# First expert stage with tokens on partitions, gates applied to each expert's output, and other queue orders around it

## The chip, the cores and the metric

One Trainium2 chip with 8 cores (two dies of four). Every core runs the same program on its own 4 of 32 batches, with no exchange between them. The time is device microseconds of the slowest core.

## What is computed

Two layers of a gated cross-attention model, each an attention over a context and an expert layer, all added to `x` (32 x 128 x 128 over all cores) through tanh gates. The part that the change touches is the expert layer of the first layer, after its router:

```
gate = sum over the top 2 of softmax(cont @ Wr + br), normalised          (tokens, 8)
h = relu(einsum('tm,emh->eth', cont, W1) + b1)                            8 experts, 64 -> 128
y = einsum('eth,ehm->etm', h, W2) + b2                                    128 -> 64
expert_out = einsum('etm,te->tm', y, gate)
spikes_moe = sigmoid(expert_out @ W_c2s + b_c2s)
decoded = spikes_moe @ W_dec + b_dec                                      then a layer norm
x = x + tanh(g_ffn[0]) * layernorm(decoded)
```

Behind it come the second layer's attention, `x = x + tanh(g_xattn[1]) * attention(norm(x), context)`, and its expert layer: 8 gated experts and a shared one with SiLU, 24 chunks of 128 hidden features.

## The kernel before

A core's 4 batches of 128 tokens form two groups of two (`G = 2`, `NB = 2`, `GT = 256` tokens). The program is written out per engine: five instruction queues (`block.tensor`, `block.vector`, `block.scalar`, `block.gpsimd`, `block.sync`), each run in its written order, with semaphores between them. Nothing is reordered by a scheduler, so the order of the work is the order of the calls in each block.

The stages are: attention of layer 1 over 16 units of four heads; the first expert layer for group 0; its tail (spikes, decoding, norm); the same front for group 1; the second layer's attention for group 0 mixed with group 1's experts; then `up(n)` and `down(n)` over 48 chunks (2 groups of 24) of the second expert layer, with group 1's tail and its attention mixed in.

An expert of the first layer is a chain over four engines. Its number `n` is 0 to 7 for group 0 and 8 to 15 for group 1. `hidden(n)` (PE, L1470 and L1471) makes features by tokens, 128x256, in one of two banks. `relu(n)` (ScalarE, L731) adds the bias. `spread_gate0(n)` (PE, L1482) multiplies the turned gates `gt0` by the selection matrix `sel0`, so that the expert's gate of each token stands on all 128 partitions. `gated0(n)` (VectorE, L1000) multiplies the two, and `expert_out(n)` (PE, L1498) adds the product with W2 to `bank_y`, features by tokens, over `expert_bias(g)`, the b2 term (L1492, L1493):

```
nc.vector.tensor_tensor(hp[:, n % 3, :], bank_g[n % 2][:, 0:GT], r[:, n % 2, :], ALU.mult)
nc.tensor.matmul(bank_y[:, 0:GT], we2[:, e * 2 * M0:(e + 1) * 2 * M0], hp[:, n % 3, :], ...)
```

So all of it needs the router's gates first. `tail_high(g)` (ScalarE, L738) and `tail_low(g)` (VectorE, L1005) split the sum into `ys`, for `tail_spikes(g)` (PE, L1505 and L1506), `tail_tanh`, `tail_decode` and the norm `d_norm` (VectorE L110, L114, L1014; POOL L125, L128), which `tail_add(g)` (VectorE, L1023) adds to `x`.

Three other things share these queues. `front_input_low(g)` (VectorE, L988) makes the low part of the stage's input `cs` for `hidden`. The weights of the second expert layer come through a ring of 8 buffers in pieces, numbered by `small = 3`: `piece_high_(i)` on ScalarE (L693) rounds a piece and `piece_low_(i)` on POOL (L600) makes the rest, 128x768 each; the first two small pieces have their rest made on VectorE (L1170). SyncE loads a ring buffer again only after the rest of the piece in it was made. `keep_warm(bank, n)` (PE, L1342) issues n matmuls of zeros. ScalarE loads its table for SiLU (L884) between `relu(10)` and `relu(11)`.

The second layer's attention for group 0: `a_rows` (VectorE, L133), `a_turn` (PE, L139), `a_turned_rows` (ScalarE, L144), `a_queries` (PE L1535, ScalarE L760), `a_scores` (PE, L1544), `a_shift` (VectorE L1040, L1044), `a_exps` (ScalarE, L772), `a_turn_weights` (PE, L1558), `a_turned` (ScalarE, L778), `a_attend` (PE, L1565), `a_totals` and `a_residual` (VectorE L1073 to L1084), then `b_norm_`, `b_rows`, `b_turn`, `b_high` (ScalarE L144, L148), `b_low` (VectorE, L152), and `up(0)` (PE, L305 to L307).

## Time and profile before

| what | value |
|---|---|
| time, median of 3 runs (lowest, highest) | 142.36 us (142.29, 142.41) |
| the profiled execution's own time | 142.32 us |
| its span on the slowest core (all cores) | 140.5 us (139.9 to 140.5) |
| granted TensorE clock, mean of each core | 0.998 to 1.000 |
| busy, share of the span: PE, PEld, DVE, ACT, POOL | 93%, 80%, 74%, 51%, 37% |
| chain that ended last, shares: PE, DVE, issue, ACT, POOL | 74%, 12%, 5%, 4%, 2% |

PE is the tensor engine's matmul part and PEld its weight loads, DVE is VectorE, ACT is ScalarE, POOL is GpSimd. Times in rows are microseconds from the start of the span. A row of the timeline gives start, length, engine, line, operation, output and inputs by name, shapes, how many instructions it merges, and in brackets how long the engine was idle before it and who released it. Merged rows of matmuls overlap in time. A float32 matmul leaves two records.

### The profile page before, as it was taken

Reading aid. Unit: us, or ns where it says so; the run is one execution under the profiler, and the core shown is the slowest. Engines: PE = TensorE matmul, PEld = TensorE weight load, DVE = VectorE, ACT = ScalarE, POOL = GpSimd, SP = SyncE. Lnnn points to the kernel's source line nnn. Section 1 sums busy time; section 2 is a strip of 40 time slices with the busy share of each in tenths; the row PEclk is TensorE's granted clock in tenths of the full one; section 3 lists DMA queues with packets and bytes.
Section 4 is the critical chain, followed back from the end, with each engine's and each line's share of the span. In section 5 each row is a group of like instructions: output and inputs, shape, how many; then the busy total and the mean of one; then the engine's idle time right before and its main releaser. Section 6 shows DMA issues by size and latency. Waiting matters only on the chain.

```text
span 140.5 us, 3066 instructions; the slowest of 8 cores (139.9 to 140.5 us)
## 1 busy us (share of the span) xinstructions
PE 131.0 (93%) x1013; PEld 112.5 (80%) x1013; DVE 104.6 (74%) x345; ACT 71.6 (51%) x169; POOL 51.8 (37%) x63
## 2 busy tenths in 40 slices
PE   6986999998998999898999999979999999999992
PEld 2464778887784888545798999979999999999992
DVE  0489999989889761685878798699869757766673
ACT  3053799887765795625855753432333433332330
POOL 8506688688170979622750257200200000000000
PEclk9999999999999999999999999999999999999999
DMA  3768996000024299000000000000000010000001
GB/s 122 169 175 193 269 314 249 0 0 7 0 45 178 69 290 245 26 0 2 5 0 0 0 0 5 0 5 0 5 0 0 5 37 0 0 7 0 0 0 37
DMA packets 4929, 8.64 MB, mean 61 GB/s; under 512 B 655, under 2 KB 2704, under 8 KB 4896
## 3 DMA queue, kind: packets, MB, share of 16 engines
q1 hardware_dynamic: 4690, 8.10, 20.2%
q0 software_dynamic: 80, 0.29, 0.7%
q8 instruction: 8, 0.13, 0.4%
q10 hardware_dynamic: 144, 0.07, 0.2%
q14 instruction: 7, 0.06, 0.1%
HBM read 8.19 MB, written 0.26 MB: 60 GB/s over the span
## 4 chain that ended last, share of the span: by engine, by line
PE 74%; DVE 12%; issue 5%; ACT 4%; POOL 2%; DVEq 0%; POOLq 0%; ACTq 0%
PE bank L1643 14%; PE bank L305 8%; PE bank L306 8%; PE bank L307 8%; PE bank L1342 5%; PE bank L1353 5%; PE bank L1498 5%; PE bank L1364 3%; DVE a_ss L942 2%; DVE a_mx L936 2%; PE bank L1482 2%; PE bank L139 1%; PE bank L1622 1%; PE bank L1523 1%; PE bank L1470 1%
## 5 line engine op out<-in xcount | busy, mean ns | idle before, releaser
L794 ACT ACTIVATE si<-bank 128x256 f32<-128x256 f32 x48 | 18.5, 385 | 32.3 <-PE bank L307 32.3
L1643 PE MATMUL bank<-l_w,gated 128*128 128x128 f32 x192 | 28.6, 274 | 0.0
L1115 DVE TENSOR_TENSOR gated<-bank,si 128x256 f32<-128x256 f32 x48 | 20.1, 419 | 6.9 <-ACT si L794 6.1
L1643 PEld LDWEIGHTS bank<-l_w,gated 128*128 128x128 f32 x192 | 25.1, 190 | 0.0
L305 PE MATMUL bank<-xh,w1l 128*128 128x256 f32 x48 | 17.9, 373 | 0.0
L595 POOL TENSOR_TENSOR a_p<-a_p 77x512 f16<-77x512 f32 x13 | 14.9, 1153 | 3.7 <-ACT a_p L685 3.3
L1342 PE MATMUL bank<-idle 128*128 128x512 bf16 x37 | 12.8, 461 | 1.2 <-DVE idle L1179 1.2
L306 PE MATMUL bank<-xl,w1h 128*128 128x256 f32 x48 | 13.6, 282 | 0.0
L307 PE MATMUL bank<-xh,w1h 128*128 128x256 f32 x48 | 13.5, 281 | 0.0
L307 PE MATMUL bank<-xh,w2h 128*128 128x256 f32 x48 | 13.4, 278 | 0.0
L306 PE MATMUL bank<-xl,w2h 128*128 128x256 f32 x48 | 13.4, 278 | 0.0
L305 PE MATMUL bank<-xh,w2l 128*128 128x256 f32 x48 | 13.4, 278 | 0.0
L1353 PE MATMUL bank<-a_kb,a_qz 128*128 128x308 f32 x32 | 11.7, 452 | 1.3 <-DVE a_qz L1163 1.1
L682 ACT ACTIVATE a_p<-bank 77x512 f32<-77x512 f32 x16 | 9.5, 594 | 2.9 <-PE bank L1364 2.6
L600 POOL TENSOR_TENSOR w1l<-ring,w1h 128x768 fp32r<-128x768 f32 x4 | 7.3, 1832 | 9.5 <-DVE router_parts L289 7.0
L1125 DVE TENSOR_TENSOR gated<-bank,gated 128x256 f32<-128x256 f32 x16 | 6.7, 420 | 5.0 <-PE bank L1622 5.0
L1142 DVE SCALAR_TENSOR_TENSOR x<-bank,l_gx,x 128x128 f32<-128x128 f32 x32 | 9.6, 341 | 1.1 <-PE bank L1643 0.5
L1364 PEld LDWEIGHTS bank<-const,a_ss 128*77 128x77 f32 x64 | 7.9, 147 | 2.7 <-DVE a_ss L942 0.5
L1364 PE MATMUL bank<-const,a_ss 128*77 128x128 f32 x64 | 9.7, 273 | 0.4 <-ACT a_p L685 0.4
L685 ACT ACTIVATE a_p<-bank 77x512 f16<-77x512 f32 x16 | 9.4, 588 | 0.0
L306 PEld LDWEIGHTS bank<-xl,w1h 128*128 128x128 f32 x48 | 9.2, 192 | 0.1
L1498 PE MATMUL bank<-gated,we 128*128 128x256 f32 x32 | 9.3, 384 | 0.0
(215 smaller groups left out, 314.1 us busy)
## 6 DMA issues: line engine op xcount, KB each, us to landing
ring<-in_w SPq DMA_DIRECT2D x8, 384.0 KB, 9.6
l_w<-in_w SPq DMA_DIRECT2D x4, 384.0 KB, 7.9
wf<-in_wf SPq DMA_DIRECT2D x1, 526.5 KB, 4.4
ring<-in_ws SPq DMA_DIRECT2D x2, 256.0 KB, 6.3
we<-in_ws SPq DMA_DIRECT2D x1, 512.0 KB, 7.8
a_wa<-in_wa SPq DMA_DIRECT2D x3, 128.0 KB, 4.1
wl<-in_wl SPq DMA_DIRECT2D x1, 265.0 KB, 4.6
x<-in_x SPq DMA_DIRECT2D x1, 256.0 KB, 3.0
```

The costliest lines, as they stand in the source:

```text
L305: nc.tensor.matmul(out, w_low, m_high, start=start, stop=False)
L306: nc.tensor.matmul(out, w_high, m_low, start=False, stop=False)
L307: return nc.tensor.matmul(out, w_high, m_high, start=False, stop=stop)
L595: nc.gpsimd.tensor_tensor(p2[:, u % 4, :], p32[:, u % 2, :], p1[:, u % 4, :], ALU.subtract)\
L794: nc.scalar.activation(si[:, n % 2, :], bank_h1[n % 2][:, 0:GT], ACT.Silu).then_inc(si_ready.sem, 1)
L1115: nc.vector.tensor_tensor(out, bank_h2[n % 2][:, 0:GT], si[:, n % 2, :], ALU.mult)\
L1142: nc.vector.scalar_tensor_tensor(out=x[:, b, :], in0=sum_at(k, t), scalar=tg[:, 3:4] if e is None else gx[:, g, t, e:e + 1], in1=x[:, b, : ...
L1342: nc.tensor.matmul(bank[:, :], idle[:, 0:128], idle[:, :], start=True, stop=True)
L1353: nc.tensor.matmul(bank_s[u % 2][:, 0:NQ * S].rearrange("t (j s) -> t j s", j=NQ), qz[:, c, b * T:(b + 1) * T], kb[:, :, b, :], start=True ...
L1364: last = nc.tensor.transpose(bank_t[u % 2][0:S, j * T:(j + 1) * T], ss[:, u % 3, j, :], ident)
L1498: nc.tensor.matmul(bank_y[:, 0:GT], we2[:, e * 2 * M0:(e + 1) * 2 * M0], hp[:, n % 3, :], start=False, stop=e == E0 - 1).then_inc(y_made.s ...
L1643: made = nc.tensor.matmul(sum_at(k, t), ag[:, n % 4, t * T:(t + 1) * T], w3[:, c * 128:(c + 1) * 128], start=first and (final or t == 0), ...
```

## The change

The experts' second product is made with tokens on partitions: the stationary operand is the relu's output for 128 tokens, the moving one is W2's 64 columns, and the output, 128 tokens by 64 features, goes to one of three banks (`bank_e`). The gate is then one number per partition, and `add_expert(n)` on VectorE multiplies each expert's output by it and adds it to `acc`, for each of the two batches apart; the last expert writes the sum twice side by side (`acc_twice`). `expert_sum(g)` on PE adds b2 times the gates and turns the two sums into `bank_y`. `spread_gate0`, `gated0`, `sel0`, its memset and its DMA go. The relus have three buffers instead of two, and neither `hidden`, `relu` nor `expert_out` of the first experts waits for the gates.

The order is changed in every queue. On VectorE `front_input_low(0)` stands ahead of `front_logits(0)`; `residual0(B - 1)` and `front_norm(1)` come behind the third addition; three pieces (`small + 1` to `small + 3`) have their rest made on VectorE behind `tail_low(0)` instead of on POOL. On ScalarE the relus of group 0 stand around the router's exponential, those of group 1 between the attention's steps, the pieces behind the relus, and the table load behind the last relu. On PE the experts' products stand between the steps of the attention, and there are fewer `keep_warm` calls in group 1.

```diff
-        bank_z, bank_g, bank_y, bank_c = banks[0:2], banks[2:4], banks[4], banks[5]
+        bank_z, bank_e, bank_y, bank_c = banks[0:2], (banks[2], banks[3], banks[5]), banks[4], banks[5]
...
-                nc.gpsimd.memset(sel0[:, :].bitcast(F32), 0.0).then_inc(sel0_zeroed.sem, 1)
...
-                pool.wait_ge(sel0_zeroed.sem, 1)
-                nc.gpsimd.dma_start(sel0[0:2 * E0, :], sel0_d.bitcast(F32R)).then_inc(sel0_in.sem, 16)
...
-                pool.wait_ge(c_ready.sem, 1)
+                pool.wait_ge(router0.steps.sem, router0.steps.upto(0))
...
-                for i in range(small + 1, small + 4):
-                    piece_low_(i)
                 d_norm.pool_inverse(nc, pool, 0, exponent)
...
                 def relu(n):
                     act.wait_ge(z_made.sem, n + 1)
-                    if n >= 2:
-                        act.wait_ge(hp_ready.sem, n - 1)
-                    nc.scalar.activation(r[:, n % 2, :], bank_z[n % 2][:, 0:GT], ACT.Relu, bias=wcol("b1", n % E0, 1))\
+                    if n >= 3:
+                        act.wait_ge(y_made.sem, n - 2)
+                    nc.scalar.activation(r[:, n % 3, :], bank_z[n % 2][:, 0:GT], ACT.Relu, bias=wcol("b1", n % E0, 1))\
                         .then_inc(r_ready.sem, 1)
...
+                def add_expert(n):
+                    g, e = divmod(n, E0)
+                    if e == 0:
+                        dve.wait_ge(router0.steps.sem, router0.steps.upto(g, 7))
+                    dve.wait_ge(y_made.sem, n + 1)
+                    for t in range(NB):
+                        made, gate = bank_e[n % 3][:, t * M0:(t + 1) * M0], router0.d[:, t, e:e + 1]
+                        if e == 0:
+                            last = nc.vector.tensor_scalar(acc[:, t, :], made, gate, None, ALU.mult)
+                        else:
...
+                            dve.wait_ge(y_summed.sem, y_summed.upto(g, NB * (e - 1) + t + 1))
+                            last = nc.vector.scalar_tensor_tensor(out=out, in0=made, scalar=gate, in1=so_far,
+                                                                  op0=ALU.mult, op1=ALU.add)
+                        last.then_inc(y_summed.sem, 1)
...
+                front_input_low(0)
                 front_logits(0)
                 output_divide(B - 1)
                 router0.vector_gates(nc, dve, 0)
-                front_input_low(0)
-                residual0(B - 1)
-                front_norm(1)
                 for e in range(E0):
-                    gated0(e)
-                    if e == 4:
+                    add_expert(e)
+                    if e == 2:
+                        residual0(B - 1)
+                        front_norm(1)
+                    if e == 5:
                         front_rows(1)
                 tail_low(0)
+                for i in range(small + 1, small + 4):
+                    piece_low_by_vector(i)
...
+                def expert_out(n):
...
+                    else:
+                        pe.wait_ge(y_summed.sem, NB * (n - 2))
+                    pe.wait_ge(r_ready.sem, n + 1)
+                    for t in range(NB):
+                        last = nc.tensor.matmul(bank_e[n % 3][:, t * M0:(t + 1) * M0], r[:, n % 3, t * T:(t + 1) * T],
+                                                we2[:, e * 2 * M0:e * 2 * M0 + M0], start=True, stop=True)
+                    last.then_inc(y_made.sem, 1)
+
+                def expert_sum(g):
...
+                    pe.wait_ge(y_summed.sem, y_summed.upto(g))
+                    for t in range(NB):
+                        last = nc.tensor.matmul(bank_y[:, t * T:(t + 1) * T], acc_twice[:, g, t, :], ident, start=False, stop=t == NB - 1,
...
+                    last.then_inc(sum_turned.sem, 1)
```

How the queues stand now is shown at three places. The first is PE behind the turn of the attention's rows of group 0 (`l_a_xn`), before and then in the change. `idle` is the warming matmul, `cs` by `wsl` and `wsh` is `hidden`, `l_a_xt` by `wl` makes the queries, `kt` by `l_qt` the scores, and `we` by `gated` is an expert's second product (`gated` here holds the relus).

```order
L139 MATMUL bank<-const,l_a_xn 128x128 [waits a_norm_rows,dn_ready]
L139 MATMUL bank<-const,l_a_xn 128x128 [waits a_norm_rows]
L1342 MATMUL bank<-idle 128x512
L1535 MATMUL bank<-l_a_xt,wl 128x256 [waits a_norm_full]
L1342 MATMUL bank<-idle 128x512 x2
L1544 MATMUL bank<-kt,l_qt 128x77 [waits q1_ready]
L1544 MATMUL bank<-kt,l_qt 128x77
L1342 MATMUL bank<-idle 128x512
L295 MATMUL bank<-const,router_parts 128x128 [waits router0_steps]
L295 MATMUL bank<-const,router_parts 128x128
L1342 MATMUL bank<-idle 128x512
L1482 MATMUL bank<-gt,sel 128x256 [waits hp_ready,router0_ready]
```

```order
L139 MATMUL bank<-const,l_a_xn 128x128 [waits a_norm_rows,dn_ready]
L139 MATMUL bank<-const,l_a_xn 128x128 [waits a_norm_rows]
L1488 MATMUL bank<-cs,wsl 128x256 [waits r_ready]
L1489 MATMUL bank<-cs,wsh 128x256
L1504 MATMUL bank<-we,gated 128x64 [waits r_ready,y_summed]
L1504 MATMUL bank<-we,gated 128x64
L1558 MATMUL bank<-l_a_xt,wl 128x256 [waits a_norm_full]
L1488 MATMUL bank<-cs,wsl 128x256 [waits r_ready]
L1489 MATMUL bank<-cs,wsh 128x256
L1504 MATMUL bank<-we,gated 128x64 [waits r_ready,y_summed]
L1504 MATMUL bank<-we,gated 128x64
L1488 MATMUL bank<-cs,wsl 128x256 [waits r_ready]
```

Between the turn and the scores there were three warming matmuls; now `hidden` of three experts and two second products stand there, each waiting for a relu.

The second place is ScalarE over the same stretch, before and then in the change; `L144` is the copy of the attention's turned rows, and `gated<-bank,wf` (before: `si<-bank,wf`) is a relu.

```order
L144 COPY l_a_xt<-bank 128x256 [waits ot_ready,p2_ready,a_norm_turned,x_done,w_done]
L760 ACTIVATE l_qt<-bank,bqs 128x256 [waits small_ready,q1_made]
L731 ACTIVATE si<-bank,wf 128x256 [waits hp_ready,z_made] x2
L300 CAST gt<-bank 128x256 [waits router0_turned]
L772 ACTIVATE l_ex<-l_ss 128x154 [waits ss1_ready]
L778 COPY l_pt<-bank 77x256 [waits p_turned]
L731 ACTIVATE si<-bank,wf 128x256 [waits hp_ready,z_made]
L884 ACT_TABLE_LOAD
```

```order
L144 COPY l_a_xt<-bank 128x256 [waits ot_ready,p2_ready,a_norm_turned,x_done,w_done]
L726 ACTIVATE gated<-bank,wf 128x256 [waits y_made,z_made]
L755 ACTIVATE l_qt<-bank,bqs 128x256 [waits small_ready,q1_made]
L726 ACTIVATE gated<-bank,wf 128x256 [waits y_made,z_made] x3
L300 CAST gt<-bank 128x256 [waits router0_turned]
L767 ACTIVATE l_ex<-l_ss 128x154 [waits ss1_ready]
L726 ACTIVATE gated<-bank,wf 128x256 [waits y_made,z_made]
L773 COPY l_pt<-bank 77x256 [waits p_turned]
L726 ACTIVATE gated<-bank,wf 128x256 [waits y_made,z_made]
L888 ACT_TABLE_LOAD
L888 ACTIVATE table<-tg 128x1
L688 CAST w2h<-ring 128x768 [waits piece_in_0]
```

One relu now stands between the copy and the scaling of the queries, three behind that, and the table load and a weight piece have moved behind the last relu, ahead of the copy for the second norm (`l_x`).

The third place is VectorE at the end of group 0's experts, before and then in the change.

```order
L133 TENSOR_SCALAR f_xn<-x,f_norm_mv,f_norm_work 128x128
L1000 TENSOR_TENSOR gated<-bank,si 128x256 [waits y_made,g_made,r_ready] x3
L1005 TENSOR_TENSOR ys<-bank,ys 64x256 [waits ys_high]
L110 BN_STATS d_norm_stats<-bank 128x6 [waits d_made]
L110 BN_STATS d_norm_stats<-bank 128x6
L114 BN_AGGR d_norm_mv<-d_norm_stats 128x2 [waits d_norm_steps] x2
L1014 SCALAR_TENSOR_TENSOR dn<-bank,d_norm_mv,gl 128x128 [waits d_norm_steps,gl_ready] x2
L1023 SCALAR_TENSOR_TENSOR x<-dn,d_norm_work,x 128x128 [waits f_bias,dn_ready,d_norm_steps]
L1023 SCALAR_TENSOR_TENSOR x<-dn,d_norm_work,x 128x128
```

```order
L1013 SCALAR_TENSOR_TENSOR acc<-bank,router_d,acc 128x64 [waits y_summed,y_made]
L1013 SCALAR_TENSOR_TENSOR acc<-bank,router_d,acc 128x64 [waits y_summed]
L1013 SCALAR_TENSOR_TENSOR acc_twice<-bank,router_d,acc 128x128 [waits y_summed,y_made]
L1013 SCALAR_TENSOR_TENSOR acc_twice<-bank,router_d,acc 128x128 [waits y_summed]
L1019 TENSOR_TENSOR ys<-bank,ys 64x256 [waits ys_high]
L1184 TENSOR_TENSOR w2l<-ring,w2h 128x768 [waits piece_low,piece_high]
L1184 TENSOR_TENSOR w1l<-ring,w1h 128x768 [waits piece_low,piece_high]
L1184 TENSOR_TENSOR w2l<-ring,w2h 128x768 [waits piece_low,piece_high]
L110 BN_STATS d_norm_stats<-bank 128x6 [waits d_made]
L110 BN_STATS d_norm_stats<-bank 128x6
L114 BN_AGGR d_norm_mv<-d_norm_stats 128x2 [waits d_norm_steps] x2
```

The low part of `ys` is followed by three pieces of 128x768 that stood on POOL, and the low part of `cs` for group 1 has moved ahead of the addition to `x`.

## Rows read from the trace of the kernel before

**Rows 1.** Stretches: length, busy us of PE, PEld, DVE, ACT, POOL, clock, DMA.
```profile
61.00:66.00 5.00, 4.30 (x22) 2.13 (x22) 3.41 (x16) 2.35 (x7) 1.11 (x2) 1.00 0.00 2
...
98.00:137.00 39.00, 39.00 (x342) 39.00 (x342) 28.13 (x89) 13.14 (x36) 0.90 (x2) 1.00 0.02 5
```

**Rows 2.** Chain that ended last, two products on PE: start us, us, what.
```profile
50.74 0.43 PE bank L1498 x2
...
89.23 0.40 PE bank L1544 x4
```

**Rows 3.** Timeline behind group 0's router: start us, us, engine, line, operation, [idle].
```profile
45.13 0.42 DVE L988 TENSOR_TENSOR cs<-c,cs 64x256 fp32r<-64x256 f32 x1
...
45.64 1.01 POOL L600 TENSOR_TENSOR wsl<-ring,wsh 128x384 fp32r<-128x384 f32 x1 [3.44 <-DVE cs L988]
...
46.38 0.30 DVE L114 BATCH_NORM_AGGREGATE f_norm_mv<-f_norm_stats 128x2 f32<-128x6 f32 x2
```

**Rows 4.** Timeline, end of group 0's experts, and two transposes on PE earlier.
```profile
36.08 0.59 PE L139 MATMUL bank<-const,f_xn 128*128 128x128 f32 x2
...
50.22 0.59 DVE L133 TENSOR_SCALAR f_xn<-x,f_norm_mv,f_norm_work 128x128 f32<-128x128 f32 x2
...
53.57 0.43 DVE L1005 TENSOR_TENSOR ys<-bank,ys 64x256 fp32r<-64x256 f32 x1 [1.20 <-ACT ys L738]
```

**Rows 5.** Timeline, two weight pieces on DVE, and group 0's decoded norm.
```profile
39.24 1.48 DVE L1170 TENSOR_TENSOR wsl<-ring,wsh 128x512 fp32r<-128x512 f32 x2
...
55.82 1.82 POOL L600 TENSOR_TENSOR w2l<-ring,w2h 128x768 fp32r<-128x768 f32 x1
...
56.59 0.49 DVE L110 BATCH_NORM_STATS2 d_norm_stats<-bank 128x6 f32<-128x128 f32 x2 [2.59 <-PE bank L1523]
...
57.12 0.25 DVE L114 BATCH_NORM_AGGREGATE d_norm_mv<-d_norm_stats 128x2 f32<-128x6 f32 x2
...
58.74 0.62 DVE L1023 SCALAR_TENSOR_TENSOR x<-dn,d_norm_work,x 128x128 f32<-128x128 f32 x2 [0.73 <-POOL d_norm_work L128]
```

**Rows 6.** Timeline, attention of layer 1 for group 0.
```profile
61.51 0.60 DVE L133 TENSOR_SCALAR l_a_xn<-x,a_norm_mv,a_norm_work 128x128 f32<-128x128 f32 x2
...
62.62 0.37 ACT L144 COPY l_a_xt<-bank 128x256 f32<-128x256 f32 x1 [0.92 <-PE bank L139]
...
64.30 0.67 PE L1544 MATMUL bank<-kt,l_qt 128*128 128x77 f32 x4
...
65.01 0.32 DVE L1040 TENSOR_REDUCE top<-bank 128x2 f32<-128x154 f32 x1 [0.80 <-PE bank L1544]
...
66.62 0.37 ACT L778 COPY l_pt<-bank 77x256 f32<-77x256 f32 x1 [0.57 <-PE bank L1558]
...
66.89 0.47 ACT L731 ACTIVATE si<-bank,wf 128x256 f32<-128x256 f32 x1
...
67.38 1.28 ACT L884 ACT_TABLE_LOAD   x1
...
67.80 0.61 DVE L1084 SCALAR_TENSOR_TENSOR x<-bank,tot,x 128x128 f32<-128x128 f32 x2
```

**Rows 7.** Timeline, from the second layer's norm to group 1's spikes.
```profile
70.46 0.60 DVE L133 TENSOR_SCALAR l_b_xn<-x,b_norm_mv,b_norm_work 128x128 f32<-128x128 f32 x2 [0.63 <-POOL b_norm_work L128]
...
71.86 0.36 ACT L144 COPY l_x<-bank 128x256 f32<-128x256 f32 x1
...
72.53 0.42 DVE L152 TENSOR_TENSOR xl<-bank,xh 128x256 fp32r<-128x256 f32 x1
...
73.93 0.38 ACT L794 ACTIVATE si<-bank 128x256 f32<-128x256 f32 x1 [0.92 <-PE bank L307]
...
76.04 0.39 PE L1505 MATMUL bank<-ys,wsl 128*128 128x256 f32 x1 [0.23 <-DVE ys L1005]
```

**Rows 8.** Timeline of DVE, a pair of 128-column accumulations and what follows it.
```profile
81.70 0.59 DVE L1142 SCALAR_TENSOR_TENSOR x<-bank,l_gx,x 128x128 f32<-128x128 f32 x2
82.22 0.41 DVE L1115 TENSOR_TENSOR gated<-bank,si 128x256 f32<-128x256 f32 x1
```

More of the change, by code:

```diff
@@ L367, in build @@
         small_in = signal("small_in", 32)
-        wf_in, wl_in, sel0_in, sel1_in = (signal(f"{n}_in", 16) for n in ("wf", "wl", "sel0", "sel1"))
+        wf_in, wl_in, sel1_in = (signal(f"{n}_in", 16) for n in ("wf", "wl", "sel1"))
         we2_in = signal("we2_in", 16)
@@ L404, in build @@
         c_made, c_full, c_high, c_ready, l_made = (signal(n) for n in ("c_made", "c_full", "c_high", "c_ready", "l_made"))
-        z_made, g_made, r_ready, hp_ready, y_made = (
-            signal(n, E0) for n in ("z_made", "g_made", "r_ready", "hp_ready", "y_made"))
+        z_made, r_ready, y_made = (signal(n, E0) for n in ("z_made", "r_ready", "y_made"))
+        y_summed, sum_turned = signal("y_summed", E0 * NB), signal("sum_turned")
+        acc, acc_twice = sb("acc", [T, NB, M0]), sb("acc_twice", [T, G, NB, 2 * M0])
         ys_high, ys_ready, m_made, d_made = (signal(n) for n in ("ys_high", "ys_ready", "m_made", "d_made"))
@@ L871, in _ @@
                 piece_high_(small + 4)
-                piece_high_(small + 5)
+                relu(E0)
+                relu(E0 + 1)
                 router0.scalar_exp(nc, act, 1)
@@ L875, in _ @@
                 a_turned_rows(0)
+                relu(E0 + 2)
                 a_queries(0)
-                relu(E0)
-                relu(E0 + 1)
+                relu(E0 + 3)
+                relu(E0 + 4)
+                relu(E0 + 5)
                 front_keep(1)
                 a_exps(0)
+                relu(E0 + 6)
                 a_turned(0)
-                relu(E0 + 2)
+                relu(E0 + 7)
                 nc.scalar.activation(table[:, :], tg[:, 0:1], ACT.Silu)
-                for e in range(3, E0 - 1):
-                    relu(E0 + e)
+                piece_high_(small + 5)
                 b_high(0)
-                relu(2 * E0 - 1)
                 for n in range(G * CH):
@@ L1261, in _ @@
                 router0.vector_gates(nc, dve, 1)
+                for e in range(3):
+                    add_expert(E0 + e)
                 a_shift(0)
[L1263 removed]
+                add_expert(E0 + 3)
                 a_totals(0)
[L1265 removed]
+                add_expert(E0 + 4)
+                add_expert(E0 + 5)
                 a_residual(0)
                 b_norm_(0)
[L1268 to L1269 removed]
+                for e in range(6, E0):
+                    add_expert(E0 + e)
                 b_rows(0)
[L1271 to L1272 removed]
                 b_low(0)
[L1274 removed]
                 b_logits(0)
@@ L1493, in expert_bias @@
-                    nc.tensor.matmul(bank_y[:, 0:GT], high, gt0[:, g, :], start=False, stop=False)
-                def expert_out(n):
-                    g, e = divmod(n, E0)
-                    pe.wait_ge(hp_ready.sem, n + 1)
-                    nc.tensor.matmul(bank_y[:, 0:GT], we2[:, e * 2 * M0:(e + 1) * 2 * M0], hp[:, n % 3, :], start=False,
-                                     stop=e == E0 - 1).then_inc(y_made.sem, 1)
+                    nc.tensor.matmul(bank_y[:, 0:GT], low, gt0[:, g, :], start=True, stop=False, skip_group_check=True)
@@ L1716, in _ @@
                 values()
+                hidden(0)
+                keep_warm(bank_y, 1)
+                hidden(1)
+                keep_warm(bank_y, 1)
+                expert_out(0)
+                hidden(2)
                 out_turn(B - 1)
-                keep_warm(bank_t[0], 2)
+                expert_out(1)
+                hidden(3)
                 out_project(B - 1)
-                keep_warm(bank_t[0], 2)
+                expert_out(2)
+                hidden(4)
+                keep_warm(bank_y, 1)
                 front_gates(0)
-                hidden(0)
-                hidden(1)
-                spread_gate0(0)
-                spread_gate0(1)
-                expert_bias(0)
-                for e in range(2, E0):
-                    hidden(e)
-                    spread_gate0(e)
-                    expert_out(e - 2)
-                for n in range(E0 - 2, E0):
-                    expert_out(n)
+                for e in range(3, E0):
+                    expert_out(e)
+                    if e + 2 < E0:
+                        hidden(e + 2)
                 front_turn(1)
+                expert_sum(0)
                 tail_decode_rows(0)
```

115 lines of the change are left out of this document (52 added, 63 removed).

## The prediction, made before the change was run

> **What bounds the kernel now.** I read the stretches first. In the second expert layer, from 98 to 137 us, PE is busy for the whole 39.00 us, while from 61 to 66 it is busy for 4.30 of 5.00 [rows 1]. The edit touches nothing in the PE-bound part, so it can gain only by letting that part start earlier, or by taking PE work out of its head. The chain of waits gives the prices of two products on PE in a filled queue: 0.43 us for an expert's second product (two records) and 0.40 for two products with 77 columns (four records) [rows 2]. The timelines then show what the head waits for. Group 0's experts wait for the router, the low part of `cs` starting at 45.13 only behind the gates [rows 3]. Group 0's spikes need `ys` at 53.57 [rows 4]. From there one serial path of norm, attention and norm runs to group 1's spikes at 76.04 [rows 5 to 7]. I count the whole effect at that last point, since from there the two programs have the same order.
>
> The profiled execution took 142.32 us, 0.04 below the median of the runs, 142.36. The sum is made against 142.32.
>
> **Part 1, group 0's experts.** `front_input_low(0)` moves ahead of the logits. It lasts 0.42, about 0.34 of it before the next operation starts, so the router is 0.34 later and the sums can start at 45.13 + 0.34 = 45.47 [rows 3]. By then hidden products, relus and second products run beside the router.
>
> An addition is now 128x64. A pair of 128-column additions starts at 81.70 and the next operation at 82.22, so one takes 0.26 of the queue and, from the pair's 0.59, lasts some 0.33 [rows 8]. The 0.42 of a 256-column product against these gives about 1 ns a column, so 64 columns less are 0.065 less: 0.195 each, 0.40 a pair as an estimate. The bounds are 0.52 a pair (as 128 columns), and 0.55 if each waits for the end of the one before (0.33 - 0.065, twice, with a little for the signal). I take 0.40 because the pair shown has waits too. An expert's last pair writes 128 columns: 0.52 + 0.08 to its end = 0.60.
>
> Six pairs, 2.40, with the residual and moments in between (45.55 to 46.68, 1.13 [rows 3]) end at 49.0, and some 0.5 of waits for experts 2, 4 and 5 on PE makes 49.5. DVE must then wait anyway: POOL's queue, two pieces, a DMA issue and the inverse, starts 0.13 earlier than 45.64, so the rows that were at 50.22 are at 50.09 [rows 3, 4]. Behind them come 0.52 for the rows, 0.40 and 0.60: sums are done at 51.61. The two transposes that turn them cost 0.59 from an idle PE, as at 36.08 [rows 4], then the copy's 0.40 and two signals of 0.04. The low part of `ys` starts at 52.67 instead of 53.57: **-0.90**. The removed memset and DMA of `sel0` are early on POOL, which then waits for ScalarE; they count nothing, and at most 0.1 if they disturbed something there.
>
> **Part 2, three pieces from POOL to DVE.** Two 128x512 pieces took 1.48, that is 0.69 each and 0.78 apart [rows 5]; 256 columns more add 0.27 as an estimate. Three then take 1.05 + 1.05 + 0.96 = 3.06 and run from 53.10 to 56.16. The cover was the 2.59 us in which DVE idled ahead of 56.59 [rows 5]. With the spikes 0.90 earlier the moments could start at 55.69, so the pieces give back 0.47: **-0.43** is left. POOL gains: its last piece ended at 57.64, 0.27 behind the moments' 57.37 [rows 5]. I take 0.20 of that (between 0 and 0.27), so the addition at 58.74 comes at 58.11 and the attention's rows at 61.51 - 0.63 = 60.88: **-0.63**.
>
> **Part 3, group 1's experts between the attention's steps.** This is the step that costs. PE now has `expert_out(10)` ahead of `a_queries`, and `expert_out(11)` ahead of `a_scores`. Each waits for a relu that stands on ScalarE behind the attention's own copy. Count from the rows' start. The copy starts at +1.11 and a relu follows a copy after 0.27 and lasts 0.47 [rows 6]: +1.85. The expert's product costs 0.67 from an idle PE, as the scores do [rows 6], the queries 0.43 more [rows 2]; with 0.04 for a signal they are made at +2.99. The scaling starts at +3.03; the relu behind it, 0.37 later (0.47 less the same overlap of 0.10), ends at +3.87. Another product is made at +4.58, `hidden(13)` 0.23, the scores 0.40 [rows 2]: +5.21, and DVE's maximum starts at +5.25. It was 65.01 - 61.51 = +3.50 [rows 6]. The loss is **1.75**; between 1.1 (products at 0.35 even from an idle PE) and 2.2.
>
> From the maximum to the residual it was 2.79 [rows 6]. The additions 11 to 13 and the totals (1.20 + 0.77) fit after the maximum and shift (0.67) in 2.64, so this stays. The residual comes at 60.88 + 5.25 + 2.79 = 68.92, after 67.80. Behind it POOL is free (its piece no longer ends after the moments, -0.14) and PE has only warming matmuls ahead of `b_turn` (-0.29: from the rows at 70.46 to the copy at 71.86 it took 1.40, against 1.11 in the other norm [rows 6, 7]). That copy comes at 72.55: **+0.69**. ScalarE's table load, 1.28 [rows 6], and a weight piece of some 0.8 now stand between the last relu, near 68.9, and that copy; they end by 71.3. Their cover is the norm, with 1.2 to spare. If it were gone, all of this would lie on the path.
>
> **Part 4, the head of the PE-bound part.** `up(0)` can start when DVE's low part is done, at 72.95 + 0.69 = 73.64, and SiLU at some 74.35, after 73.93. But the two products of 0.43 that came behind `up(0)` are gone, and `ys` no longer waits for them. ScalarE does SiLU, the router's exponential and `ys` (from about 74.75), DVE the product and the low part (75.15 to 75.58), and the spikes start near 75.62 instead of 76.04 [rows 7]: **-0.42**. PE idles 0.6 here.
>
> **Sum:** 142.32 - 0.42 = **141.9 us**. PE's total work falls by more (16 gate products), but it falls where PE was waiting.
>
> **Rivals.**
> 1. Slower: each addition starts only when the one before it in `acc` has ended, 0.55 a pair. Group 0 then gets 0.9 more in six pairs, 0.5 of it covered, and 0.3 in the last two; 0.7 eats what part 1 brings and the decoded norm is about 0.2 late. In group 1 the three additions in the residual's window cost 0.45 with 0.15 covered, 0.3. That is 142.9. It decides from 0.48 a pair. The pair in rows 8, started 0.26 apart while lasting 0.33, speaks against it. The Trainium skill, "VectorE: DVE Perf Modes", section "The DRAIN you can't avoid", says that the next operation does not start until the pipe has emptied; by that rule this rival would hold. The 0.26 is against it. Chance 0.12.
> 2. Slower: the granted clock falls to its 1.2 GHz level in group 1, where ten warming matmuls are gone ahead of the residual and PE works for about 5 of 8 us. Some 3 us of PE work on the path doubles, in part: 144. The clock stayed at 1.00 in all stretches shown, with 4.30 of 5 us busy [rows 1]. The Trainium skill, "TensorE: Matmul & The Clock Gate", section "Part 1: The HAM clock gate (the "warmup" mystery)", says that an idle engine falls back to half rate. No row here shows a fall. Chance 0.06.
> 3. No change: part 3 costs 2.1, or the spikes stay behind DVE's queue of router steps, and 0.3 to 0.5 more is lost: 142.3. For it: four engines hand over to each other here, and each signal that I miss costs 0.04 to 0.1. Chance 0.22.
> 4. Faster than forecast: products behind an idle PE cost 0.35, not 0.67, and part 3 costs 1.1: 141.2. Chance 0.22.
> 5. The coupling of part 3 doesn't bind at all, as the relus come early: 140.3. The order of the queues speaks against it. Chance 0.04.
>
> **How the numbers follow.** The forecast, 141.9, has the remaining 0.34, its own range being 141.6 to 142.1. A difference of 0.2%, 0.28 us, is about what a measurement can tell from none. Faster: 0.34 less a tail of 0.04, with rivals 4 and 5: 0.56. Same: most of rival 3 and that tail, 0.22. Slower: rivals 1 and 2 and a rest of rival 3 that goes beyond 142.6: 0.22. The range is 141.0 to 142.9: it leaves out rivals 2 and 5 and an edge of 1 and 4.
>
> **What would show it.** Right: `ys` of group 0 some 0.9 earlier, three 128x768 subtractions on DVE of about 0.96 each with no idle time between them and the moments, the attention's maximum 5.2 us behind its rows, group 1's `ys` ahead of its place by 0.4, and from 80 us the same profile shifted. Wrong: additions more than 0.24 apart, a granted clock below 1.00, a maximum less than 4.8 us behind the rows, or spikes of group 1 no earlier than `up(1)`'s end by more than 0.6.

## The result and the profile after

| | before | after |
|---|---|---|
| median of 12 runs (lowest, highest) | 142.41 us (142.23, 142.50) | 143.12 us (142.44, 145.96) |
| ratio, 95% interval | | 1.0036 (1.0024 to 1.0049) |
| the profiled execution's own time | 142.32 us | 145.50 us |
| its spans, all cores | 139.9 to 140.5 us | 140.2 to 143.4 us |

The change makes the kernel slower, by 0.36% where 0.3% less was forecast. This ratio and those below leave out runs over 1.5% above the fastest of their kernel, or with one die over 1% longer than the other at a lower clock: here the three of 145.5 us and more. The spans by core tell that there are two questions. This view gives span and mean granted clock of each core of the profiled execution of after:

```profile
core 1: 140.7 us, clock 0.998
...
core 5: 143.4 us, clock 0.964
core 6: 143.2 us, clock 0.964
```

Six cores have spans of 140.2 to 140.7 us, 0.2 to 0.3 above the range of before; two are 3 us longer, and the time is that of the slowest. So first: why does a core at full clock gain nothing? Then: what happens on cores 5 and 6?

**A core at full clock.** Core 1, timeline, group 0's experts and their end (start us, us, engine, line, operation, [idle before, releaser]); these rows answer to [rows 3, 4]:

```profile
45.51 0.17 DVE L289 TENSOR_TENSOR router_parts<-router_d,router_parts 128x16 fp32r<-128x16 f32 x1
45.61 0.47 DVE L1005 TENSOR_SCALAR acc<-bank,router_d 128x64 f32<-128x64 f32 x2
...
45.77 1.00 POOL L599 TENSOR_TENSOR wsl<-ring,wsh 128x384 fp32r<-128x384 f32 x1 [3.62 <-DVE router_parts L289]
...
46.00 0.48 DVE L1013 SCALAR_TENSOR_TENSOR acc<-bank,router_d,acc 128x64 f32<-128x64 f32 x2
...
50.34 0.60 DVE L133 TENSOR_SCALAR f_xn<-x,f_norm_mv,f_norm_work 128x128 f32<-128x128 f32 x2 [0.26 <-POOL f_norm_work L128]
...
51.25 0.60 DVE L1013 SCALAR_TENSOR_TENSOR acc_twice<-bank,router_d,acc 128x128 f32<-128x128 f32 x2
...
51.91 0.71 PE L1520 MATMUL bank<-const,acc_twice 128*128 128x128 f32 x4 [0.30 <-DVE acc_twice L1013]
...
53.06 0.43 DVE L1019 TENSOR_TENSOR ys<-bank,ys 64x256 fp32r<-64x256 f32 x1 [1.21 <-ACT ys L733]
```

The first two pairs of additions start 0.39 apart, as forecast. `ys` comes at 53.06: 0.51 earlier than before, not 0.90. The router's last step is this one in before, on the same core; now it starts 0.59 later, at 45.51, and POOL's queue and the rows (50.34) wait behind it:

```profile
44.92 0.18 DVE L289 TENSOR_TENSOR router_parts<-router_d,router_parts 128x16 fp32r<-128x16 f32 x1
```

The same timeline through the pieces and the decoded norm, answering to [rows 5] and the first of [rows 6]:

```profile
53.52 0.96 DVE L1184 TENSOR_TENSOR w2l<-ring,w2h 128x768 fp32r<-128x768 f32 x1
...
54.58 0.96 DVE L1184 TENSOR_TENSOR w1l<-ring,w1h 128x768 fp32r<-128x768 f32 x1
...
54.98 1.05 PE L1546 MATMUL bank<-half_w,tm 128*128 128x128 f32 x8
...
55.65 0.96 DVE L1184 TENSOR_TENSOR w2l<-ring,w2h 128x768 fp32r<-128x768 f32 x1
...
56.63 0.50 DVE L110 BATCH_NORM_STATS2 d_norm_stats<-bank 128x6 f32<-128x128 f32 x2
...
57.71 0.71 POOL L128 TENSOR_TENSOR d_norm_work<-d_norm_work,exponent 128x2 f32<-128x2 f32 x1
...
58.18 0.42 DVE L990 TENSOR_TENSOR cs<-c,cs 64x256 fp32r<-64x256 f32 x1 [0.26 <-ACT cs L716]
...
58.64 0.61 DVE L1037 SCALAR_TENSOR_TENSOR x<-dn,d_norm_work,x 128x128 f32<-128x128 f32 x2
```

The moments have no idle time ahead of them: they wait for the pieces, since PE had the decoded rows (L1546) at 56.03. The addition to `x` finds `cs`'s low part in front of it, although POOL was done at 58.42. It starts 0.10 earlier than before.

The attention of group 0 and its end, answering to [rows 6, 7]:

```profile
61.26 0.60 DVE L133 TENSOR_SCALAR l_a_xn<-x,a_norm_mv,a_norm_work 128x128 f32<-128x128 f32 x2 [0.41 <-POOL a_norm_work L128]
...
62.36 0.37 ACT L144 COPY l_a_xt<-bank 128x256 f32<-128x256 f32 x1 [1.26 <-PE bank L139]
...
62.63 0.48 ACT L726 ACTIVATE gated<-bank,wf 128x256 f32<-128x256 f32 x1
...
63.25 0.63 PE L1504 MATMUL bank<-we,gated 128*128 128x64 f32 x4 [0.77 <-ACT gated L726]
...
63.72 0.65 PE L1558 MATMUL bank<-l_a_xt,wl 128*128 128x256 f32 x2
...
65.39 0.63 PE L1504 MATMUL bank<-we,gated 128*128 128x64 f32 x4 [0.79 <-ACT gated L726]
...
66.75 0.32 DVE L1054 TENSOR_REDUCE top<-bank 128x2 f32<-128x154 f32 x1 [1.77 <-PE bank L1567]
...
69.49 0.61 DVE L1098 SCALAR_TENSOR_TENSOR x<-bank,tot,x 128x128 f32<-128x128 f32 x2
69.50 1.28 ACT L888 ACT_TABLE_LOAD   x1
...
72.97 0.37 ACT L144 COPY l_x<-bank 128x256 f32<-128x256 f32 x1 [1.25 <-PE bank L139]
...
76.15 0.39 PE L1528 MATMUL bank<-ys,wsl 128*128 128x256 f32 x1 [0.34 <-DVE ys L1019]
```

Twice PE stands idle, for 0.77 and 0.79, ahead of an expert's product that waits for a relu, while the turned rows and then the scaled queries are ready before PE gets to them. The maximum comes 5.49 behind the rows, where it was 3.50. The table load costs nothing: it ends at 70.78, and the copy that it could hold back starts at 72.97 after 1.25 of idle time. Group 1's spikes start at 76.15, 0.11 later than before instead of 0.42 earlier. The cores reach this part up to 0.6 us apart, so a length says more than a place: from `c` of group 0 (ScalarE, 40.61 on core 1 before and 40.57 after) to the spikes, the cores take 35.39 to 35.43 before, and the six at full clock 35.58 to 35.61 after. The order costs each of them 0.16 to the spikes.

**A core whose clock falls.** Windows of core 5 in after (length, busy us of PE, PEld, DVE, ACT, POOL with counts, granted clock, DMA share, GB/s):

```profile
60.00:63.00 3.00, 2.23 (x17) 1.69 (x17) 2.39 (x13) 0.96 (x3) 0.66 (x1) 1.00 0.00 0
63.00:66.00 3.00, 2.21 (x14) 1.99 (x14) 1.49 (x9) 1.20 (x3) 0.73 (x1) 0.88 0.00 0
66.00:69.00 3.00, 3.00 (x16) 3.00 (x16) 1.87 (x9) 1.37 (x4) 0.06 (x1) 0.50 0.00 0
69.00:72.00 3.00, 3.00 (x17) 3.00 (x16) 1.40 (x7) 2.07 (x4) 1.75 (x1) 0.50 0.00 0
72.00:75.00 3.00, 3.00 (x10) 1.62 (x11) 2.12 (x10) 1.12 (x3) 1.48 (x3) 0.50 0.02 5
```

From a point between 65 and 66 us to one between 75 and 76 the clock is at 0.50, the 1.2 GHz level, and group 1's spikes start at 78.97, 2.8 behind those of core 1. It fell behind a stretch in which PE was busy for three quarters of the time. The first two windows of core 5 in before, and then those of core 4 in after, which kept its clock:

```profile
60.00:63.00 3.00, 2.68 (x14) 1.19 (x12) 2.63 (x12) 0.59 (x2) 1.04 (x2) 1.00 0.00 0
63.00:66.00 3.00, 2.62 (x14) 1.52 (x15) 1.53 (x8) 1.81 (x5) 0.72 (x1) 1.00 0.01 3
```

```profile
60.00:63.00 3.00, 2.23 (x17) 1.68 (x17) 2.42 (x12) 1.06 (x4) 0.77 (x2) 1.00 0.00 0
63.00:66.00 3.00, 2.21 (x16) 1.99 (x17) 1.65 (x10) 1.21 (x3) 0.73 (x1) 1.00 0.00 0
```

Before had more work on PE there. But within one execution of after, core 4 was busy for the same 2.23 and 2.21 us as core 5 and stayed at 1.00: this busy time alone doesn't decide it, and what decides on which core a fall comes is not shown. In the 12 runs the three of 145.5 us and more had one or two cores with a mean clock of 0.964, four of 143.08 to 143.30 had one or two at 0.986 to 0.988, and five of 142.44 to 142.83 had none below 0.997. That is 11 of 96 core executions, but 7 of 12 runs, since one core is enough. The kernel before is not quite free of it: of its 52 runs one had a single core at 0.976 (145.31 us), and one a whole die at 0.91 (150.34 us).

### The profile page after: what moved, and what is told of

Read it like the earlier page. It is cut to its first block, busy times and chain, and to the rows that moved or that the text cites. A ratio compares the mean times of both kernels' runs of the same rounds, so it can differ in the third digit from the quotient of the medians.

```text
span 143.4 us, 3135 instructions; the slowest of 8 cores (140.2 to 143.4 us)
## 1 busy us (share of the span) xinstructions
PE 131.6 (92%) x1032; PEld 116.1 (81%) x1032; DVE 108.2 (75%) x364; ACT 71.5 (50%) x169; POOL 44.9 (31%) x58
## 4 chain that ended last, share of the span: by engine, by line
PE 73%; DVE 12%; ACT 5%; issue 4%; DMA 3%; SPq 1%; DVEq 0%; ACTq 0%
PE bank L1665 14%; PE bank L305 8%; PE bank L306 7%; PE bank L307 7%; PE bank L1504 5%; PE bank L1371 4%; PE bank L1360 3%; PE bank L1382 3%; DMA const<-in_const 3%; PE bank L1488 2%; ACT gated L726 2%; DVE a_ss L944 2%; DVE a_mx L938 2%; PE bank L1396 2%; PE bank L1436 1%
## 5 line engine op out<-in xcount | busy, mean ns | idle before, releaser
L1504 PE MATMUL bank<-we,gated 128*128 128x64 f32 x64 | 11.0, 306 | 2.3 <-ACT gated L726 2.2
L1504 PEld LDWEIGHTS bank<-we,gated 128*128 128x128 f32 x64 | 10.1, 227 | 3.3 <-issue 2.1
L1360 PE MATMUL bank<-idle 128*128 128x512 bf16 x32 | 11.5, 477 | 1.2 <-DVE idle L1193 1.2
L726 ACT ACTIVATE gated<-bank,wf 128x256 f32<-128x256 f32 x16 | 7.3, 474 | 5.0 <-PE bank L1489 5.0
```

Source lines behind the costliest of these rows:

```text
L726: nc.scalar.activation(r[:, n % 3, :], bank_z[n % 2][:, 0:GT], ACT.Relu, bias=wcol("b1", n % E0, 1))\
L1360: nc.tensor.matmul(bank[:, :], idle[:, 0:128], idle[:, :], start=True, stop=True)
L1504: last = nc.tensor.matmul(bank_e[n % 3][:, t * M0:(t + 1) * M0], r[:, n % 3, t * T:(t + 1) * T], we2[:, e * 2 * M0:e * 2 * M0 + M0], start ...
```

## The experiments

Two theories were to be told apart. **Coupling:** the products that PE issues ahead of the attention's queries and scores make the attention wait for relus; that cancels what the front gained. **Clock:** fewer warming matmuls and those idle stretches let the clock fall on single cores, which moves the median. They can both hold. The runs come from three chips, with the kernel before run on each: one chip has the warmed gaps, both products late, the pieces on POOL and the kernel before with fewer warming matmuls (median of before 142.36), one the late low part of `cs` and the three variants (142.34), one the single late product and the filled idle stretch (142.55). The letters in the expectations name them anew in each; the text after each says which.

### Warming matmuls in the gaps

```diff
                 hidden(E0 + 3)
+                keep_warm(bank_y, 3)
                 expert_out(E0 + 2)
                 a_queries(0)
                 hidden(E0 + 4)
+                keep_warm(bank_y, 3)
                 expert_out(E0 + 3)
```

> The change with six warming matmuls more, three each ahead of the second products of experts 10 and 11, where PE of the changed kernel waits 0.77 and 0.79 us for a relu. Theory A (the clock falls on some cores because PE idles too much between the attention's steps once ten warming matmuls are gone): no core below a mean clock of 0.995, spans of all cores near 140.5 to 140.8, time 142.6. Rival B (the clock falls because of the kind of the products, 64 columns behind full weight loads): cores at 0.964 and 0.986 still appear, times of 143.1 to 145.9 among the runs. The place of the attention's maximum stays 5.4 to 5.6 us behind its rows either way, since three matmuls of 0.22 fit in the wait.

Median 142.60 of 12 runs, ratio to before 1.0019 (1.0010 to 1.0028). In ten runs, 142.44 to 142.99, no core had a clock below 0.996, against 7 of 12 runs of after with one below 0.99. The other two were disturbed in another way: in one (152.68) all four cores of a die were at 0.87 to 0.88, in the other (249.1) six cores at 0.55 to 0.57, core 1 already at 0.61 in its first 40 us, far ahead of the stretch in question. The kernel before had its die at 0.91 in the same series, so such falls come with either kernel. As the profile is that of the 249.1 us, the place of the maximum can't be read for this run. The clock theory is borne out: six matmuls of zeros take 0.5 us from the median, from 1.0036 to 1.0019 in the ratio. What is left, 0.2%, is the order itself.

### Both products behind the attention's steps

```diff
-                expert_out(E0 + 2)
                 a_queries(0)
+                expert_out(E0 + 2)
                 hidden(E0 + 4)
-                expert_out(E0 + 3)
-                hidden(E0 + 5)
                 a_scores(0)
+                hidden(E0 + 5)
+                expert_out(E0 + 3)
```

> The change with the second product of expert 10 behind the attention's queries and that of expert 11 behind the scores, on PE alone. Theory (the products wait for relus that stand behind the attention's own copies, and hold the attention up by 2.0 us): the maximum starts 3.6 to 3.9 us behind the rows instead of 5.5, the start of the second expert layer comes 1.5 us earlier and the time is 141.0 to 141.4 where the clock holds. Rival (the additions on VectorE ahead of the maximum are the bound): the maximum stays beyond 5 us and the time above 142.3.

`hidden(E0 + 5)`, that is `hidden(13)`, moves behind the scores too. Median 141.08 (140.99 to 141.50), ratio 0.9919 (0.9905 to 0.9932): faster than both kernels. Core 1, timeline:

```profile
61.24 0.60 DVE L133 TENSOR_SCALAR l_a_xn<-x,a_norm_mv,a_norm_work 128x128 f32<-128x128 f32 x2 [0.40 <-POOL a_norm_work L128]
...
62.77 0.70 PE L1558 MATMUL bank<-l_a_xt,wl 128*128 128x256 f32 x2 [0.30 <-ACT l_a_xt L144]
...
64.03 0.67 PE L1567 MATMUL bank<-kt,l_qt 128*128 128x77 f32 x4
...
64.89 0.31 DVE L1054 TENSOR_REDUCE top<-bank 128x2 f32<-128x154 f32 x1
...
74.60 0.39 PE L1528 MATMUL bank<-ys,wsl 128*128 128x256 f32 x1 [0.37 <-DVE ys L1019]
```

The rows come at the same time as in after (61.26), the maximum 3.65 behind them instead of 5.49, and the spikes 1.55 earlier. The rival, additions on VectorE as the bound, is out. The clock stayed at 0.998 or more on every core in all five runs, with no warming matmul added, so with the two gaps closed no fall was seen. In the windows from 60 and 63 us PE works for 2.57 and 3.00 of 3 us on core 1.

### One product behind the queries, the other left ahead of the scores

```diff
-                expert_out(E0 + 2)
                 a_queries(0)
+                expert_out(E0 + 2)
                 hidden(E0 + 4)
```

> The changed kernel with one difference: PE issues expert 10's second product behind the attention's queries instead of ahead of them; expert 11's stays ahead of the scores, as does hidden(13). Theory A (each product ahead of a step of the attention costs the path what its relu makes it wait): the turned rows to the queries as in the kernel with both products behind (queries 1.53 behind the rows of the attention, maximum then between the two kernels, near +4.6, against +5.49 in the changed kernel and +3.65 with both behind), spikes of group 1 near 75.3 on an undisturbed core, time 142.0 (141.7 to 142.3), ratio to before 0.997. Theory C (only the second product, expert 11's ahead of the scores, binds, since ScalarE's relus come at the same times either way): maximum at +5.3 or later, spikes at 75.9, 142.6 or more. Theory D (only the first binds): maximum +3.9, 141.3. Theory B (clock): PE keeps two products' worth of work nearer together, so the granted clock should stay at 1.00 on all or nearly all cores.

Median 141.98 (141.63 to 142.28), ratio 0.9956 (0.9940 to 0.9972), all clocks at 0.998 or more. Core 0, timeline:

```profile
61.67 0.60 DVE L133 TENSOR_SCALAR l_a_xn<-x,a_norm_mv,a_norm_work 128x128 f32<-128x128 f32 x2 [0.40 <-POOL a_norm_work L128]
...
66.28 0.32 DVE L1054 TENSOR_REDUCE top<-bank 128x2 f32<-128x154 f32 x1 [0.88 <-PE bank L1567]
```

The queries start 1.53 behind the rows, at 63.20, the maximum 4.61 behind. So the first product costs the path 0.88 (5.49 against 4.61) and the second 0.96 (4.61 against 3.65), the latter with `hidden(13)`, which moved with it. Coupling holds, and neither "only the first" nor "only the second" does. The spikes came at 75.67, 0.4 later than expected, as this core's rows were 0.4 later.

### The pieces back on POOL

```diff
+                for i in range(small + 1, small + 4):
+                    piece_low_(i)
                 d_norm.pool_inverse(nc, pool, 0, exponent)
```

(and their three calls on VectorE taken out)

> The change with the three 128x768 pieces back on POOL, behind its two bias additions. If the pieces on VectorE are what holds up the decoded norm's moments: these start at about 56.1 instead of 56.6, but POOL's last piece ends near 57.9, so the inverse ends 0.4 later than in the change and the time is 0.2 above it. Rival (the pieces on VectorE are a plain loss): 0.4 below the change.

Median 145.77 (143.55 to 145.97), and in each of the six runs at least one core was at 0.964 or 0.988. The ratio, 1.0093 (1.0076 to 1.0111), is that of two runs alone, 143.55 and 143.79, each with a core at 0.988. Core 1, timeline:

```profile
55.99 1.81 POOL L599 TENSOR_TENSOR w2l<-ring,w2h 128x768 fp32r<-128x768 f32 x1
56.13 0.50 DVE L110 BATCH_NORM_STATS2 d_norm_stats<-bank 128x6 f32<-128x128 f32 x2 [2.60 <-PE bank L1546]
58.16 0.71 POOL L128 TENSOR_TENSOR d_norm_work<-d_norm_work,exponent 128x2 f32<-128x2 f32 x1
58.90 0.61 DVE L1039 SCALAR_TENSOR_TENSOR x<-dn,d_norm_work,x 128x128 f32<-128x128 f32 x2 [0.23 <-POOL d_norm_work L128]
```

With the pieces on POOL the moments start at 56.13 instead of 56.63, so on VectorE they cost 0.50 there. But POOL is then late with its inverse and the addition to `x` comes at 58.90, 0.26 behind after. Moving them was worth about a quarter of a microsecond; the cores at full clock agree, with spans of 140.64 on average against 140.43 in after. The other 2.4 of the median are the clock, which falls more often here; why a shift of 0.26 does that was not tried.

### The kernel before with fewer warming matmuls

```diff
                 front_logits(1)
-                keep_warm(bank_y, 6)
+                keep_warm(bank_y, 2)
                 hidden(E0)
                 hidden(E0 + 1)
-                keep_warm(bank_y, 3)
+                keep_warm(bank_y, 2)
                 a_turn(0)
-                keep_warm(bank_y, 1)
                 a_queries(0)
-                keep_warm(bank_y, 2)
                 a_scores(0)
-                keep_warm(bank_y, 1)
                 front_gates(1)
-                keep_warm(bank_y, 1)
```

> The kernel before with ten of its fourteen warming matmuls of group 1 taken out and nothing else. Theory A (idle PE lets the clock fall): cores with a mean clock of 0.96 to 0.99 appear in some runs and those runs are 1 to 3 us longer; a run without such a core is at 142.4. Rival B (the kind of the new products does it): all cores stay at 0.997 or more and all runs at 142.3 to 142.5.

Median 144.54 (144.26 to 144.82), ratio 1.0154 (1.0139 to 1.0169). Five to eight cores fell in each run. Core 4, windows:

```profile
57.00:60.00 3.00, 1.78 (x10) 0.71 (x8) 2.22 (x9) 2.29 (x4) 1.28 (x4) 1.00 0.01 2
60.00:63.00 3.00, 2.28 (x9) 1.26 (x10) 2.60 (x13) 0.59 (x2) 0.88 (x2) 0.63 0.00 0
63.00:66.00 3.00, 2.44 (x8) 1.47 (x8) 0.92 (x6) 1.20 (x3) 0.72 (x1) 0.50 0.01 3
```

So the new products are not needed for the fall; taking warming matmuls away is enough. Cores that kept full clock had spans of 139.7 to 140.5, 140.03 on average, against 140.24 for the kernel before in the same series: the warming matmuls themselves cost the path some 0.2.

### The low part of `cs` behind the attention's norm

To the kernel with both products late:

```diff
-                front_input_low(1)
                 tail_add(0)
                 a_norm_(0)
+                front_input_low(1)
```

> The change with products late (e2), and the low part of cs for group 1 behind the moments of the attention's norm, as before. Theory: in the changed kernel that low part waits for ScalarE and ends 0.18 us after POOL has the decoded norm's inverse ready, so the addition to x and all behind it come 0.15 to 0.2 earlier: 140.9. Rival (no effect, since hidden products then start later): 141.1, or later additions of experts 8 to 10 hold the maximum up.

Median 148.19 (143.93 to 148.47). The clock fell on most cores in each of the five runs, in the profiled one on five, with means of 0.941 to 0.986. Core 4, windows:

```profile
57.00:60.00 3.00, 1.35 (x8) 0.70 (x8) 2.37 (x10) 1.35 (x3) 1.29 (x4) 1.00 0.01 4
60.00:63.00 3.00, 2.58 (x16) 2.06 (x17) 2.69 (x15) 0.94 (x3) 0.64 (x1) 0.84 0.01 3
63.00:66.00 3.00, 2.89 (x13) 2.29 (x11) 1.10 (x8) 1.19 (x4) 0.74 (x1) 0.59 0.00 0
```

PE now waits 1.05 for the low part ahead of `hidden(8)`, here on core 7:

```profile
59.73 0.39 PE L1488 MATMUL bank<-cs,wsl 128*128 128x256 f32 x1 [1.05 <-DVE cs L990]
```

And the expected gain was not there even at full clock. On that core the addition to `x` comes 1.82 behind the decoded norm's moments instead of 2.01, but the rows 2.77 behind the addition instead of 2.62, since the low part stands there now: 0.04 is gained. Then the second products of experts 8 and 9, issued late behind `hidden(8)`, stand in PE's queue ahead of the turn: the copy comes 2.33 behind the rows (60.64) instead of 1.10, the maximum 4.72 instead of 3.65, the spikes at 75.22. That theory fell: the addition to `x` behind `cs`'s low part was no loss that a plain exchange gets back.

To tell the clock's share of this from the queue's, the same kernel with its idle stretch filled:

```diff
                 front_logits(1)
-                keep_warm(bank_y, 2)
+                keep_warm(bank_y, 6)
                 hidden(E0)
```

> The kernel with both products late and the low part of cs for group 1 made behind the attention's norm (which took 148.2 with a low granted clock on most cores, and 139.8 to 140.0 of span on a core at full clock), with one difference: six warming matmuls instead of two behind the router's logits of group 1, which fill the 1.05 us in which PE was idle ahead of hidden(8) with work that ends before its input is there. Theory B (the idle stretch of PE lets the clock fall, and nothing else in that kernel costs more than 0.9): granted clock 0.99 or more on all cores, spans 139.6 to 140.1 everywhere, time 142.0 (141.7 to 142.3), some 6 us less than without the four matmuls. Rival (the clock falls by what else that order does, or warming matmuls of zeros do not hold it): most cores still at 0.94 to 0.99, time over 145. Either way it stays slower than the kernel with both products late (141.1), since hidden(8) still waits for the low part.

Median 142.43 (142.31 to 142.57), no core below 0.998, ratio 0.9995 (0.9985 to 1.0005). The two kernels ran on different chips, on which the kernel before differs by 0.2 us; against that, four matmuls of zeros are worth close to 6 us. The spans, 139.8 to 140.8, reach 0.7 above what was expected; the maximum stays 4.73 behind the rows on core 0 (65.69 and 60.96). Without the four matmuls the cores at full clock had spans of 139.95 on average, against 138.88 with both products late. So of the 7.1 us between the medians of those two kernels about 1.1 is the order, and the other 6 are the clock.

### Three variants of the best order

One of the three pieces on POOL again (to the kernel with both products late):

```diff
+                piece_low_(small + 1)
                 d_norm.pool_inverse(nc, pool, 0, exponent)
...
-                for i in range(small + 1, small + 4):
+                for i in range(small + 2, small + 4):
```

> The change with products late (e2), and the first of the three pieces on POOL, the other two on VectorE. Theory (the pieces outlast their cover on VectorE by 0.57 us): the first piece on POOL ends near 54.3, the last on VectorE near 56.4, so the moments start 0.25 earlier, but the addition to x gains at most 0.18 of it, since the low part of cs is then in front of it at the same time: 141.0 or the same as e2. Rival (POOL's piece slows VectorE's, or delays its own inverse): 0.2 slower.

Median 141.10 (141.00 to 141.34), ratio 0.9921 (0.9905 to 0.9938): no measurable difference from 141.08. Over the eight cores the moments start 0.28 earlier on average than in the kernel with both products late (56.04 against 56.32), but the addition to `x` comes 2.25 to 2.28 behind them instead of 2.00 to 2.02: `cs`'s low part, which waits for ScalarE, is still in front of it. The rows start at 60.91 on average, against 60.95. So two pieces or three on VectorE make no difference to the rows.

The table load ahead of the last relu again (to the same kernel):

```diff
                 a_turned(0)
-                relu(E0 + 7)
                 nc.scalar.activation(table[:, :], tg[:, 0:1], ACT.Silu)
+                relu(E0 + 7)
```

> e2 with ScalarE's table load in front of the last relu instead of behind it. Theory (the place of the load matters only through the last relu): the relu comes 1.2 us later, the last expert's addition ends near 70.5 instead of 70.2 on VectorE, where the second norm's rows start at 70.4: 0.1 to 0.2 slower than e2. Rival (the table load is a step on the path): 1 us slower.

Median 141.05 (140.98 to 141.18), ratio 0.9913 (0.9898 to 0.9928). The place of the table load does not matter within 0.1 us; the small loss that was expected is not there.

One piece on POOL and the late low part of `cs` together:

> Both edits of f1 and f2 on top of e2. Theory: the moments start 0.25 earlier and nothing stands between inverse and addition, so the addition comes 0.4 to 0.45 earlier than in e2: 140.6 to 140.7. If the two edits hide each other's gain the sum is no more than the larger of the two.

Median 147.77 (143.18 to 148.12). The clock falls as with the late low part alone (core 1: 0.60 in the window from 60 us, 0.50 in the four behind it, 0.74 from 75 to 80). The cores that kept full clock, none of them in the profiled run, had spans of 139.4 to 140.0, 139.72 on average: 0.2 below the late low part alone, but 0.8 above the kernel with both products late. So this order gains nothing either, where 0.4 had been expected.

## Why the prediction was wrong, step by step

The forecast was 141.9 in a range of 141.0 to 142.9, with spikes at 75.62. Two things failed. The schedule brought no gain: on a core at full clock the spikes came at 76.15, 0.53 later than forecast: 0.39 by part 1 and 0.24 by part 3, less 0.10 that came back elsewhere. With that alone the time would still be in the range, as the five runs without a fallen core have a median of 142.57. What took it to 143.12, outside, is the granted clock, a rival that had been given 0.06.

1. **Part 1, additions: right.** A pair takes 0.39 to 0.40 as estimated. Rival 1 (0.55 a pair) is false: four additions that each need the sum of the second one before take 0.86 in all (64.13 on core 1), 0.20 apart, while the last lasts 0.27. The prediction cites the Trainium skill, "VectorE: DVE Perf Modes", section "The DRAIN you can't avoid", for this rival. The same paragraph adds that an operation that is not held starts earlier than that, and the starts here, closer together than the length, agree with this part of it.
2. **Part 1, the rest: -0.51, not -0.90.** This is the largest term that was mis-sized. 0.25 is the router: the low part of `cs` ahead of the logits was put at 0.34, and the router's last step comes 0.59 later (45.51 against 44.92). POOL's queue waits for that step and starts at 45.77 instead of 45.51, and so the rows come at 50.34, not 50.09, and the sums at 51.85 instead of 51.61. The two transposes, which as float32 leave four records, and the way to the copy took 0.75 instead of 0.63.
3. **Part 2: right in sum, in part by luck.** From `ys` to the attention's rows the change gives back 0.26 (8.20 us against 7.94 before), where 0.27 was forecast. But the moments come 0.55 later behind `ys`, not 0.47. POOL being free early brings 0.14 at the addition, not 0.20, as `cs`'s low part lies on VectorE in front of it. And 0.15, which the sum didn't have, comes back between the addition and the rows, where that low part stood before. So -0.25 instead of -0.63 at the rows is what part 1 was short of.
4. **Part 3: the mechanism right, the size 1.99 instead of 1.75.** Each of the two hand-overs from a relu to a product costs 0.14, where 0.04 was put for a signal: the relu of 62.63 ends at 63.11, the product starts at 63.25. The residual 2.74 behind the maximum (2.79 forecast) and the free table load: right. The runs with one and with no product ahead show that this term is the whole difference between a loss and 0.8% gained.
5. **Part 4:** the copy came at 72.97 instead of 72.55, the sum of the points above less 0.15 gained behind the residual; from `up(0)` to the spikes 2.02 against 1.98.
6. **Rival 2, the granted clock: it came true in part, and its chance was far too small.** It was dismissed by a row with 4.30 of 5 us busy at clock 1.00 [rows 1], which said nothing of less busy stretches. In group 1 PE had fewer warming matmuls and, by part 3's own working, two stretches of waiting. The price was put at 144 for every run; it is about 1 or 3 us for a run in which a core falls, and nothing otherwise, which gave a median of 143.12. The Trainium skill, "TensorE: Matmul & The Clock Gate", section "Part 1: The HAM clock gate (the "warmup" mystery)", says an idle engine falls back to half rate. The trace shows the half rate, 0.50 on core 5, but behind an engine that was mostly busy: PE worked for 2.23 and 2.21 of 3 us there, and its longest idle times between 57 and 66 us are 0.77 and 0.79.

The ratio of 1.0036 is so about 0.2% of schedule (the run with warmed gaps: 1.0019) and about as much of clock.

## What to carry to other kernels

When work is interleaved with a latency-bound chain on an in-order queue, look for fillers that stand ahead of the chain's step and wait for an engine that the chain also uses, and try them behind it: here each of two such products cost 0.9 us. Check then what step they stand ahead of next, as the late low part showed. Before taking warming matmuls out, look at the windows of every core, not only of the slowest or the mean, and count the chance of a fall eight times, once for each core, at its full price, since the slowest core is the time. After a change that opens idle time on PE, a few matmuls of zeros in the gap are a cheap test of whether the clock is the cause.

## What was not expected of the hardware

- The clock falls on single cores, and which one can't be told ahead: the same program had two cores at a mean of 0.964 in one run and none in the next, all cores running the same instructions. Where single cores fell, the means come in steps: 0.986 to 0.988 (about 1 us longer), 0.974 to 0.976 (1.5 to 3), 0.963 to 0.964 (2 to 3.5), 0.941 to 0.942 (about 6).
- While the clock is low, PE can show as busy for 3.00 of 3 us with fewer instructions (16 on core 5 against 25 on core 1 in 66 to 69 us): the busy column hides the fall, the clock column shows it.
- A 128x768 subtraction from SBUF takes 0.96 on VectorE and 1.81 on POOL, and on VectorE three in a row start 1.06 apart.
